# The front of a transformer's attention stage: two layer norms folded into one set of moments, or run one after the other

## The chip, the cores and the metric

The kernel runs on one core of a Trainium2 chip as a single program. The metric is the device time of one execution in microseconds (us). A core has a matrix engine (TensorE, here PE), a vector engine (VectorE, DVE), a scalar engine (ScalarE, ACT), a general engine (GpSimd, POOL) and one that issues transfers (SyncE, SP). They run their own instruction lists and meet only at semaphores. PE writes to PSUM; the others read and write SBUF, and DVE and ACT read PSUM as well.

## The reference

The input x has 8 x 512 tokens of 128 numbers. Three blocks follow: a feed-forward half-block, an RWKV-6 linear-attention block, and the same feed-forward half-block again. Each starts with a plain layer norm; the feed-forward block adds a second one with weights, then attention with 16 heads of 8, a projection, and a layer of 8 experts with one chosen per token.

```python
def _layernorm(x, axis=-1, eps=1e-05):
    m = jnp.mean(x, axis=axis, keepdims=True)
    v = jnp.var(x, axis=axis, keepdims=True)
    return (x - m) / jnp.sqrt(v + eps)

x = x + 0.5 * _L0_ffn_ref(_layernorm(x, axis=-1), ...)      # z = _layernorm(x) is kept: the block adds onto it
x = x + _L0_attn_ref(_layernorm(x, axis=-1), ...)
x = x + 0.5 * _L0_ffn_ref(_layernorm(x, axis=-1), ...)

# inside _L0_ffn_ref, with its own x (= z):
x = x + _msa(_layernorm(x, ln1_w, ln1_b), w_qkv, w_proj)     # norm of a norm
x = x + _moe_mlp(_layernorm(x, ln2_w, ln2_b), gate_w, gate_b, w1, w2)
```

So the start of the feed-forward block needs two arrays: z, the norm of x, and zn, the norm of z. In exact arithmetic zn is x minus its mean, times a second factor that follows from the same variance v: z has variance v/(v+eps), so zn = (x - m) / sqrt(v(1+eps) + eps squared).

## The kernel before

`program` runs a feed-forward block (`ffn(0)`), the recurrence, the second feed-forward block (`ffn(1)`) and a last sum. `ffn` is a chain of stages with a barrier of all engines after each: `qkv_phase`, `attention_phase`, `project_phase`, `route_phase`, `expert_phase`. The change lies in `qkv_phase` alone, which thus runs twice.

`qkv_phase` cuts the 4096 tokens into 8 slices (SL = 8) of 512 tokens; a slice is a tile of 128 partitions x 4 token groups (ST = 4) x 128 channels. For each slice it makes z (kept in z_all for the projection stage) and zn, turns zn over on PE (line 453), scales it with ln1 weights on ACT into hT (line 409), multiplies hT by the q, k and v weights on PE (lines 443 and 447), copies q and k into high parts on ACT (line 405) and the rest into low parts on DVE (line 390), and stores both by DMA (line 337). v is copied to v_all on ACT (line 415).

The order on each engine is written by hand. `pipeline` calls `step(j, i, present)` for j = 0 to 10 (six turns written out, one loop turn with j = 6 and 7, then three more); `present(k)` says that slice j - k exists, i is the parity of j and picks one of two buffers, o = 1 - i is the other. In step j DVE takes the moments of slice j (four bn_stats, four bn_aggr, two small tensor_scalar, lines 354 to 364), writes zn and z of slice j - 1 (eight tensor_scalar of 128 x 128, lines 373 and 375), and the low parts of slice j - 3. POOL raises both factors of a slice to the power -0.5 in one instruction (line 427). PE in step j multiplies slice j - 3 and then turns slice j - 2 over. ACT in step j copies the high parts of slice j - 3, makes hT of slice j - 2 and copies v of slice j - 3.

The class `LayerNorm` (lines 100 to 178) is a helper that the projection stage, the turn stage and the recurrence use already; `qkv_phase` does not use it before the change. Its lines show in the profile of those stages under the names ln_, lnr_ and gn_.

## Time and profile before

| what | value |
|---|---|
| median of 3 runs | 1614.12 us (1612.85 to 1616.95) |
| profiled execution | 1614.12 us, its span 1612.3 us |
| mean granted TensorE clock | 0.865 of full speed |
| busy in the span | PE 1249.0, DVE 1081.1, ACT 867.6, POOL 670.4 us |
| `qkv_phase`, first execution | DVE's first instruction at 5.81 us, its last at 47.26 us |
| `qkv_phase`, second execution | DVE's first instruction at 957.08 us, its last at 999.01 us |

A stage is read from its own stretch of the trace, since the shares of the whole span mix stages with different limits. The start of an instruction and its length are both listed; the next instruction of an engine may start before the one before it has ended, so what an engine pays for an instruction is the distance between starts (its pace), and the length is what a waiting engine sees.

### The profile page before, as it was taken

The page shows a single profiled execution, that of the slowest core. Times are in us where ns is not written, and L with a number is a line of the kernel's source. Part 1 is how long each engine was busy: PE and PEld are TensorE (multiplying, and loading weights), DVE is VectorE, ACT ScalarE, POOL GpSimd, SP SyncE. Part 2 cuts the span into 40 slices and gives each one's busy share as a digit, 9 for nine tenths or more (in the row PEclk, how much of TensorE's full clock was granted, in tenths as well). Part 3 has the DMA queues.
Part 4 walks back from the last instruction along what each step waited for, and adds up shares of the span by engine and source line. Part 5 has one row for each costly group of instructions (what it writes and reads, how often), then busy time and mean ns, then how long its engine had stood idle before and what let it go on. Part 6 is the DMA issues. An engine that isn't in the chain of part 4 may idle for free. (4 is left out here: it accounts for less than half of the span.)

```text
span 1612.3 us, 39108 instructions
## 1 busy us (share of the span) xinstructions
PE 1249.0 (77%) x12568; PEld 692.4 (43%) x12569; DVE 1081.1 (67%) x1594; ACT 867.6 (54%) x1764; POOL 670.4 (42%) x783
## 2 busy tenths in 40 slices
PE   5499999999862197268788746799999999670693
PEld 3244444444361197125455434244444444360593
DVE  8688888888273032758788757888888987261132
ACT  4188888888730154224334314388888888420351
POOL 4323333333333565246566632333333333335462
PEclk9689999999975599589899859699999999765797
DMA  5412434421031121100000005211111110121124
GB/s 187 133 42 77 104 97 101 109 67 43 3 90 32 44 68 41 52 1 3 3 3 2 3 1 218 58 43 55 49 45 54 46 48 29 33 72 39 50 70 117
DMA packets 105591, 94.01 MB, mean 58 GB/s; under 512 B 16665, under 2 KB 77820, under 8 KB 105488
## 3 DMA queue, kind: packets, MB, share of 16 engines
q1 hardware_dynamic: 96656, 82.10, 18.2%
q0 software_dynamic: 4608, 8.44, 1.6%
q10 hardware_dynamic: 4224, 2.10, 0.4%
q8 instruction: 64, 1.05, 0.3%
q14 instruction: 39, 0.32, 0.1%
HBM read 50.56 MB, written 33.63 MB: 52 GB/s over the span
## 5 line engine op out<-in xcount | busy, mean ns | idle before, releaser
L818 DVE TENSOR_REDUCE maxima<-ps 128x2 f32<-128x1024 f32 x512 | 624.1, 1226 | 90.2 <-PE ps L647 85.3
L800 ACT ACTIVATE probs<-ps 128x512 f32<-128x512 f32 x1024 | 553.2, 593 | 89.6 <-PE ps L674 75.5
L647 PE MATMUL ps<-k_stack,q_stack 62*128 62x512 f32 x1024 | 387.2, 477 | 35.4 <-DMA k_stack<-k_split 24.2
L674 PE MATMUL ps<-q_stack,k_stack 64*128 64x512 f32 x1024 | 391.5, 460 | 0.3
L684 PE MATMUL ps<-probs,v_stack 128*32 128x256 f32 x4096 | 328.7, 393 | 1.1 <-ACT probs L800 1.0
L613 POOL TENSOR_TENSOR inv<-o_rows,minus_one 128x16 f32<-128x16 f32 x64 | 186.0, 2906 | 237.5 <-ACT o_rows L781 237.5
L647 PEld LDWEIGHTS ps<-k_stack,q_stack 62*128 62x128 f32 x1024 | 158.2, 193 | 229.5 <-issue 113.2
L674 PEld LDWEIGHTS ps<-q_stack,k_stack 64*128 64x128 f32 x1024 | 159.7, 186 | 16.9 <-issue 6.9
L684 PEld LDWEIGHTS ps<-probs,v_stack 128*32 128x32 f32 x4096 | 81.0, 108 | 172.8 <-issue 112.8
L1167 DVE COPY w_now<-w 128x512 f32 x80 | 34.3, 429 | 147.6 <-issue 78.5
L1148 ACT ACTIVATE xT<-ps,ln_b,ln_w 128x128 f32<-128x128 f32 x80 | 36.6, 458 | 159.8 <-PE ps L1119 158.2
L1119 PE MATMUL ps<-ident,xt 128*128 128x128 f32 x80 | 23.2, 290 | 110.7 <-DMA xt<-sorted 110.5
L1190 POOL DMA_INDIRECT expert_out<-yt,number x80 | 78.8, 985 | 68.8 <-issue 51.5
L1125 PE MATMUL ps<-xT,w_now 128*128 128x128 f32 x640 | 88.3, 283 | 0.0
L1132 PE MATMUL ps<-w,hidT 128*128 x640 | 84.8, 276 | 0.0
L1064 POOL DMA_INDIRECT sorted<-rows,slot x64 | 61.7, 963 | 55.0 <-DVEq L996 36.1
L1125 PEld LDWEIGHTS ps<-xT,w_now 128*128 128x128 f32 x640 | 80.6, 198 | 0.6 <-ACT xT L1148 0.6
L1132 PEld LDWEIGHTS ps<-w,hidT 128*128 128x128 f32 x640 | 78.3, 193 | 0.1
L606 POOL CAST neg_wide<-maxima 128x16 fp32r<-128x16 f32 x64 | 12.6, 196 | 157.7 <-DVE maxima L818 157.7
L1153 ACT ACTIVATE hidT<-ps 128x512 f32<-128x512 f32 x80 | 47.8, 597 | 37.0 <-PE ps L1125 36.1
L1596 POOL TENSOR_TENSOR r_kx<-r_kx,r_k_factor 128x512 f32<-128x512 f32 x48 | 61.6, 1284 | 10.2 <-PE ps L1774 6.9
L1577 POOL TENSOR_TENSOR r_mixed<-r_shift,zT 128x512 f32<-128x512 f32 x40 | 58.3, 1465 | 14.0 <-DVE r_shift L1453 14.0
(207 smaller groups left out, 1685.3 us busy)
## 6 DMA issues: line engine op xcount, KB each, us to landing
q_stack<-q_split SPq DMA_DIRECT2D x256, 64.0 KB
k_stack<-k_split SPq DMA_DIRECT2D x512, 32.0 KB
q_split<-q_parts SPq DMA_DIRECT2D x16, 512.0 KB, 2.8
k_split<-k_parts SPq DMA_DIRECT2D x16, 512.0 KB, 3.6
sorted<-padding SPq DMA_DIRECT2D x10, 516.0 KB, 4.7
xt<-sorted SPq DMA_DIRECT2D x80, 64.5 KB
w<-in_L_ffn_w SPq DMA_DIRECT2D x16, 256.0 KB, 3.2
y_in<-rows SPq DMA_DIRECT2D x16, 256.0 KB, 2.8
```

What stands on the lines that cost most here:

```text
L613: g_.tensor_tensor(inv[:], o_rows[:, :, :, DK], minus_one[:], ALU.pow).then_inc(inv_ready, 1)
L647: mm = t.matmul(psS[:, h, :], qs[g][score_rows(h), h // 2, u * P:(u + 1) * P], ks[g][score_rows(h), h // 2, :], start=True, stop=True)
L674: t.matmul(ring("e", u, n), ks[g][half(h), h // 2, u * P:(u + 1) * P], qs[g][half(h), h // 2, :], start=True, stop=True).then_inc(e_ready, 1)
L684: last = t.matmul(psO[VW * h:VW * (h + 1), here], vs[g][:, u, h, :], probs[u % 2][:, h, here], start=(u == 0 and part == 0), stop=(u == TP ...
L800: a.activation(probs[u % 2][:, h, :], ring("e", u, n), ACT.Exp, scale=float(DK) ** -0.5).then_inc(e_read, 1)
L818: v.tensor_reduce(maxima[i][:, :, pair, u:u + 1], psS[:, 2 * pair:2 * pair + 2, :], AX_X, ALU.max, negate=True).then_inc(s_read, 1)
L1064: pool.indirect_dma_start(xs, bass.IndirectOffsetOnAxis(ap=slot[:, i:i + 1], axis=0), rows[:, i, :], None).then_inc(scattered, 16)
L1125: last = t.matmul(psH[o][:, c * P:(c + 1) * P], w1_now[o][:, c * P:(c + 1) * P], xT[o][:], start=True, stop=True)
L1132: last = t.matmul(psY[i][:, 0:P], hidT[i][:, c, :], s["w2"][:, ds(second_expert, 1), c, :], start=(c == 0), stop=(c == HC - 1))
L1190: pool.indirect_dma_start(ys, bass.IndirectOffsetOnAxis(ap=number[out_slot][:], axis=0), yt[out_slot][:], None, bounds_check=TOK - 1, oob_ ...
L1577: g.tensor_tensor(mixed[f][:], shift[f % 2][:], x, ALU.add).then_inc(mixed_ready.sem, 1)
L1596: g.tensor_tensor(dst[:].rearrange("p (k m) -> p k m", m=m), src[:].rearrange("p (k m) -> p k m", m=m), k_factor[l][:].rearrange("p n two ...
```

## The change

The moments and the ten small steps on DVE go, and so does POOL's one power per slice. In their place stand two instances of `LayerNorm`, one after the other: `lna` makes z from x, `lnb` makes zn from z. Each instance centres on DVE (sum, mean, subtract), squares on ACT, sums the squares and makes the variance on DVE, and raises to the power and scales on POOL. `lnb` works on slice j - 1 in the step in which `lna` works on slice j. PE's waits name `lnb`; its instructions and those of SP stay the same and stand in the same order.

The helper's methods that the changed stage calls (line numbers are the same in both kernels):

```python
    def center(self, vec, n, src, i=0):                                   # DVE, lines 134 to 140
        v.tensor_reduce(self.total[:], src, AX_X, ALU.add).then_inc(self.mean_step, 1)
        vec.wait_ge(self.mean_step, 2 * n + 1)
        v.tensor_scalar(self.mean[:], self.total[:], 1.0 / self.width, None, ALU.mult).then_inc(self.mean_step, 1)
        vec.wait_ge(self.mean_step, 2 * n + 2)
        if not isinstance(n, int) or n >= self.bufs:
            vec.wait_ge(self.done, n - self.bufs + 2)
        v.tensor_tensor(self.centered[i][:], src, self.wide(self.mean[:]), ALU.subtract).then_inc(self.is_centered, 1)
    def squares(self, act, n, i=0):                                       # ACT, line 144
        act.wait_ge(self.is_centered, n + 1)
        self.nc.scalar.activation(self.square[:], self.centered[i][:], ACT.Square).then_inc(self.is_squared, 1)
    def variance(self, vec, n, i=0):                                      # DVE, lines 151 and 153
        ...
        v.tensor_reduce(self.square_sum[:], self.square[:], AX_X, ALU.add).then_inc(self.sum_step, 1)
        vec.wait_ge(self.sum_step, n + 1)
        v.tensor_scalar(self.var[:, i, :], self.square_sum[:], 1.0 / self.width, self.eps, ALU.mult,
                        ALU.add).then_inc(self.var_ready, 1)
    def scale(self, pool, n, dst, i=0, *waits):                           # POOL, lines 159 and 165
        self.power_(pool, n, i)                                           # rstd = var ** -0.5
        wait_apart(pool, self.passed, (self.pool_step, n + 1), *waits)
        self.nc.gpsimd.tensor_tensor(dst, self.centered[i][:], self.wide(self.rstd[:, i, :]), ALU.mult).then_inc(self.done, 1)
```

The diff:

```diff
@@ -310,13 +310,8 @@
             return ctx.semaphore(name)
 
 
-        stats, moments = sb("stats", [P, ST, 6]), sbs("moments", [P, ST, 2])
-        spread, scales, power = sbs("spread", [P, 2, ST]), sbs("scales", [P, 2, ST]), sb("power", [P, 2, ST])
-        stats_made, moments_made, spread_made, scales_made, normed = (
-            sem("stats_made"), sem("moments_made"), sem("spread_made"), sem("scales_made"), sem("normed"))
-        power_set = sem("power_set")
+        lna = LayerNorm(nc, ctx, "lna", ST, EPS, bufs=2)
+        lnb = LayerNorm(nc, ctx, "lnb", ST, EPS, bufs=2)
         zn, hT = sbs("zn", [P, ST, P]), sbs("hT", [P, SW])
         parts = {k: sbs(k + "_parts", [P, SPLITS, SW], F32R) for k in "qk"}
         ones_set, turned, h_ready = sem("ones_set"), sem("turned"), sem("h_ready")
@@ -348,47 +343,24 @@
             def _(vec):
                 v = nc.vector
 
-                def moments_of(j, i):
-                    after(vec, moments_made, j, 1)
-                    for q in range(ST):
-                        v.bn_stats(stats[:, q, :], x_all[:, j * ST + q, :] if isinstance(j, int)
-                                   else x_all[:, ds(j * ST + q, 1), :].rearrange("p a c -> p (a c)")).then_inc(stats_made, 1)
-                    after(vec, normed, j, 2)
-                    for q in range(ST):
-                        vec.wait_ge(stats_made, ST * j + q + 1)
-                        last = v.bn_aggr(moments[i][:, q, :], stats[:, q, :])
-                    last.then_inc(moments_made, 1)
-                    vec.wait_ge(moments_made, j + 1)
-                    after(vec, scales_made, j, 2)
-                    v.tensor_scalar(spread[i][:, 0, :], moments[i][:, :, 1], EPS, None, ALU.add)
-                    v.tensor_scalar(spread[i][:, 1, :], moments[i][:, :, 1], 1.0 + EPS, EPS * EPS, ALU.mult,
-                                    ALU.add).then_inc(spread_made, 1)
-
-                def norm(j, i):
-                    vec.wait_ge(scales_made, j + 1)
-                    after(vec, turned, j, 2)
-                    for q in range(ST):
-                        x = x_all[:, ds(j * ST + q, 1), :].rearrange("p a c -> p (a c)")
-                        z = z_all[:, ds(j * ST + q, 1), :].rearrange("p a c -> p (a c)")
-                        v.tensor_scalar(zn[i][:, q, :], x, moments[i][:, q, 0:1], scales[i][:, 1, q:q + 1],
-                                        ALU.subtract, ALU.mult)
-                        last = v.tensor_scalar(z, x, moments[i][:, q, 0:1], scales[i][:, 0, q:q + 1],
-                                               ALU.subtract, ALU.mult)
-                    last.then_inc(normed, 1)
-
                 def step(j, i, present):
                     o = 1 - i
                     if present(0):
                         if load is not None:
                             after_same_parity(vec, s["x_loaded"][i], j, i)
-                        moments_of(j, i)
+                        lna.center(vec, j, x_all[:, ds(j * ST, ST), :], i)
                     if present(1):
-                        norm(j - 1, o)
+                        lna.wait_done(vec, j - 1)
+                        lnb.center(vec, j - 1, z_all[:, ds((j - 1) * ST, ST), :], o)
                     if present(3):
                         for k in "qk":
                             after(vec, high[k], j, 3)
                             v.tensor_tensor(parts[k][o][:, 1, :], psX[k][o], parts[k][o][:, 0, :].bitcast(F32),
                                             ALU.subtract).then_inc(low[k], 1)
+                    if present(0):
+                        lna.variance(vec, j, i)
+                    if present(1):
+                        lnb.variance(vec, j - 1, o)
 
                 pipeline(vec, SL, 3, step)
 
@@ -403,6 +375,10 @@
                             after(act, made[k], j, 3)
                             after_same_parity(act, stored[k][o], j - 3, o, 2)
                             a.activation(parts[k][o][:, 0, :], psX[k][o], ACT.Copy).then_inc(high[k], 1)
+                    if present(0):
+                        lna.squares(act, j, i)
+                    if present(1):
+                        lnb.squares(act, j - 1, o)
                     if present(2):
                         after(act, turned, j, 2)
                         after(act, made["v"], j, 4)
@@ -421,14 +397,16 @@
                 g = nc.gpsimd
 
                 def step(j, i, present):
+                    o = 1 - i
                     if present(0):
-                        pool.wait_ge(spread_made, j + 1)
-                        after(pool, normed, j, 2)
-                        g.tensor_tensor(scales[i][:], spread[i][:], power[:], ALU.pow).then_inc(scales_made, 1)
-                g.memset(power[:], -0.5).then_inc(power_set, 1)
-                pool.wait_ge(power_set, 1)
+                        lna.scale(pool, j, z_all[:, ds(j * ST, ST), :], i)
+                    if present(1):
+                        free = [] if isinstance(j, int) and j < 3 else [(turned, j - 2)]
+                        lnb.scale(pool, j - 1, zn[o][:], o, *free)
+                lna.start(pool)
+                lnb.start(pool)
                 g.memset(v_all[:, :, :, DK:], 1.0).then_inc(ones_set, 1)
-                pipeline(pool, SL, 0, step)
+                pipeline(pool, SL, 1, step)
 
             @block.tensor
             def _(pe):
@@ -448,7 +426,7 @@
                                             s["w_qkv"][:, 2 * P:], start=True, stop=True)
                         last.then_inc(made["v"], 1)
                     if present(2):
-                        after(pe, normed, j, 2)
+                        lnb.wait_done(pe, j - 2)
                         for q in range(ST):
                             last = t.transpose(psT[i][:, q * P:(q + 1) * P], zn[i][:, q, :], s["ident"][:])
                         last.then_inc(turned, 1)
```

How the instructions stand. DVE before, the turn of step 5 (names: moments, spread and scales are the small arrays of the two factors, parts the high and low parts):

```order
L354 BN_STATS stats<-x_all 128x6 x4
L359 BN_AGGR moments_136<-stats 128x2 x4
L363 TENSOR_SCALAR spread_138<-moments_136 128x4
L364 TENSOR_SCALAR spread_138<-moments_136 128x4
L373 TENSOR_SCALAR zn_148<-x_all,moments_135,scales_139 128x128
L375 TENSOR_SCALAR z_all<-x_all,moments_135,scales_139 128x128
...
L390 TENSOR_TENSOR q_parts_152<-ps,q_parts_152 128x512
L390 TENSOR_TENSOR k_parts_154<-ps,k_parts_154 128x512
```

The pair of lines 373 and 375 stands four times there. DVE now, the same step:

```order
L134 TENSOR_REDUCE lna_total<-x_all 128x4
L136 TENSOR_SCALAR lna_mean<-lna_total 128x4
L140 TENSOR_TENSOR lna_centered_142<-x_all,lna_mean 128x512
L134 TENSOR_REDUCE lnb_total<-z_all 128x4
L136 TENSOR_SCALAR lnb_mean<-lnb_total 128x4
L140 TENSOR_TENSOR lnb_centered_158<-z_all,lnb_mean 128x512
L358 TENSOR_TENSOR q_parts_172<-ps,q_parts_172 128x512
L358 TENSOR_TENSOR k_parts_174<-ps,k_parts_174 128x512
L151 TENSOR_REDUCE lna_square_sum<-lna_square 128x4
L153 TENSOR_SCALAR lna_var<-lna_square_sum 128x4
L151 TENSOR_REDUCE lnb_square_sum<-lnb_square 128x4
L153 TENSOR_SCALAR lnb_var<-lnb_square_sum 128x4
```

Both low parts now stand between the centring and the sums of squares, and the second reduction reads z, which another engine writes. On POOL one turn now holds four instructions in the place of one power of 128x8:

```order
L159 TENSOR_TENSOR lna_rstd<-lna_var,lna_power 128x4
L165 ISA
L165 TENSOR_TENSOR z_all<-lna_centered_142,lna_rstd 128x512
L159 TENSOR_TENSOR lnb_rstd<-lnb_var,lnb_power 128x4
L71 REGISTER_ALU
L165 TENSOR_TENSOR zn_168<-lnb_centered_158,lnb_rstd 128x512
```

Both wide multiplications read and write SBUF, and z of slice j is written ahead of zn of slice j - 1. On ACT the two squares stand behind the high parts and ahead of hT:

```order
L377 ACTIVATE q_parts_172<-ps 128x512
L377 ACTIVATE k_parts_174<-ps 128x512
L144 ACTIVATE lna_square<-lna_centered_142 128x512
L144 ACTIVATE lnb_square<-lnb_centered_158 128x512
L385 ACTIVATE hT_171<-ps,ln_b,ln_w 128x512
L391 ACTIVATE v_all<-ps 128x64x8
```

The two high parts and hT had no instruction between them before.

## Rows read from the trace of the kernel before

**Rows 1.** Windows: stretch us, length, busy us (instructions) of PE, PEld, DVE, ACT, POOL; PEclk, DMA.

```profile
5.00:52.00 47.00, 29.31 (x128) 18.30 (x128) 36.93 (x160) 21.06 (x33) 14.80 (x10) 1.00 0.62 218
...
446.00:500.00 54.00, 34.22 (x190) 31.46 (x191) 36.35 (x73) 15.36 (x24) 16.37 (x16) 0.69 0.24 69
```

**Rows 2.** Timeline, DVE mid-stage: start us, length us, engine, line, operation, tiles, [idle before].

```profile
28.24 0.86 DVE L354 BATCH_NORM_STATS2 stats<-x_all 128x6 f32<-128x128 f32 x4
...
31.62 0.68 DVE L390 TENSOR_TENSOR q_parts<-ps,q_parts 128x512 fp32r<-128x512 f32 x1
...
32.82 0.86 DVE L354 BATCH_NORM_STATS2 stats<-x_all 128x6 f32<-128x128 f32 x4
```

**Rows 3.** Timeline, PE of the same steps.

```profile
27.89 1.98 PE L443 MATMUL ps<-hT,w_qkv 128*128 128x512 f32 x4 [0.87 <-ACT hT L409]
...
30.60 0.60 PE L453 MATMUL ps<-ident,zn 128*128 128x128 f32 x4
```

**Rows 4.** Timeline, the stage's start (DVE, then PE).

```profile
5.81 0.87 DVE L354 BATCH_NORM_STATS2 stats<-x_all 128x6 f32<-128x128 f32 x4 [0.97 <-DMA x_all<-in_L_attn_x]
...
11.23 1.11 PE L453 MATMUL ps<-ident,zn 128*128 128x128 f32 x4 [11.23 <-DVE z_all L375]
...
13.21 3.78 PE L443 MATMUL ps<-hT,w_qkv 128*128 128x512 f32 x4 [0.87 <-ACT hT L409]
...
18.06 0.60 PE L453 MATMUL ps<-ident,zn 128*128 128x128 f32 x4
```

**Rows 5.** Timeline, the end of the stage and the second execution's ends.

```profile
43.14 0.60 PE L453 MATMUL ps<-ident,zn 128*128 128x128 f32 x4
...
47.26 0.69 DVE L390 TENSOR_TENSOR k_parts<-ps,k_parts 128x512 fp32r<-128x512 f32 x1 [0.17 <-ACT k_parts L405]
...
957.08 0.87 DVE L354 BATCH_NORM_STATS2 stats<-x_all 128x6 f32<-128x128 f32 x4 [1.31 <-PEq L63]
...
999.01 0.69 DVE L390 TENSOR_TENSOR k_parts<-ps,k_parts 128x512 fp32r<-128x512 f32 x1 [0.17 <-ACT k_parts L405]
```

**Rows 6.** Timeline, one pass of the helper in the projection stage (DVE, ACT, POOL).

```profile
449.47 0.69 DVE L134 TENSOR_REDUCE ln_total<-x 128x4 f32<-128x512 f32 x1
...
450.19 0.17 DVE L136 TENSOR_SCALAR ln_mean<-ln_total 128x4 f32<-128x4 f32 x1
...
450.40 0.69 DVE L140 TENSOR_TENSOR ln_centered<-x,ln_mean 128x512 f32<-128x512 f32 x1
...
451.12 0.63 ACT L144 ACTIVATE ln_square<-ln_centered 128x512 f32<-128x512 f32 x1 [0.92 <-DVE ln_centered L140]
...
452.50 0.17 DVE L153 TENSOR_SCALAR ln_var<-ln_square_sum 128x4 f32<-128x4 f32 x1
...
452.59 0.69 DVE L942 TENSOR_TENSOR x<-z_all,ps 128x512 f32<-128x512 f32 x1
...
452.76 1.01 POOL L159 TENSOR_TENSOR ln_rstd<-ln_var,ln_power 128x4 f32<-128x4 f32 x1 [10.81 <-DVE ln_var L153]
...
453.94 1.04 POOL L165 TENSOR_TENSOR normed<-ln_centered,ln_rstd 128x512 f32<-128x512 f32 x1 [0.18 <-POOL ln_rstd L159]
```

**Rows 7.** Timeline, DVE beside POOL's scaling, three places.

```profile
454.03 0.97 DVE L136 TENSOR_SCALAR ln_mean<-ln_total 128x4 f32<-128x4 f32 x1
...
480.42 1.04 POOL L165 TENSOR_TENSOR normed<-ln_centered,ln_rstd 128x512 f32<-128x512 f32 x1 [0.29 <-POOL ln_rstd L159]
...
480.60 1.41 DVE L140 TENSOR_TENSOR ln_centered<-x,ln_mean 128x512 f32<-128x512 f32 x1
...
1426.73 1.04 POOL L165 TENSOR_TENSOR normed<-ln_centered,ln_rstd 128x512 f32<-128x512 f32 x1 [0.34 <-POOL ln_rstd L159]
...
1427.11 0.69 DVE L134 TENSOR_REDUCE ln_total<-x 128x4 f32<-128x512 f32 x1
```

**Rows 8.** Source lines 159 and 1596: count, shortest/median/longest ns, first and last start, forms.

```profile
L159 POOL TENSOR_TENSOR lnr_rstd<-lnr_var,lnr_power x8: 1006/1377/1557, 651.3 to 680.2; 128x4 f32<-128x4 f32 x8
...
L1596 POOL TENSOR_TENSOR r_kx<-r_kx,r_k_factor x48: 1041/1290/1605, 715.3 to 933.1; 128x512 f32<-128x512 f32 x48
```


## The prediction

> **What bounds the stage now.** I read the busy time by stretch first, then the timeline of the two `qkv_phase` executions, then the projection stage, because it runs the very helper that the change puts in. The attention stage is separated by a barrier and its lists don't change, so the question is how much later each of the two stages ends.
>
> The first execution keeps DVE busy for 36.93 us, PE for 29.31, ACT for 21.06 and POOL for 14.80 of 47 us [rows 1]. The reader is to see that DVE is nearly full in mid-stage: from the statistics of one slice to those of the next it takes 32.82 - 28.24 = 4.58 us with no gap [rows 2]. Yet DVE isn't what ends the stage. PE turns a slice over at 30.60 and, three slices later, the last one at 43.14: (43.14 - 30.60)/3 = 4.18 us per slice [rows 3, 5]. This is a ring of PE and ACT (q and k, v, turning, hT, again q and k, where PE sat 0.87 us idle on hT). DVE started ahead by some slices and only eats up its lead. From DVE's first instruction to the end of its last one the stage takes 47.26 + 0.69 - 5.81 = 42.14 us, the second time 999.01 + 0.69 - 957.08 = 42.62 us [rows 4, 5]. So a DVE step of up to about 4.6 us is free, and all above it shows, as long as the start isn't later too.
>
> **The change, part by part.** *Removed from DVE, per step:* bn_stats, bn_aggr, the two small ones and eight tensor_scalar, which is 4.58 less the two low parts. Two low parts take 32.82 - 31.62 = 1.20 us, 0.60 each [rows 2], so 3.38 us go.
>
> *Added to DVE, per step,* by the pace of the helper's own instructions in the projection stage [rows 6]: reduction to mean 450.19 - 449.47 = 0.72, mean to subtraction 0.21, the subtraction 0.60 (the pace of the low parts, the same kind and size): 1.53 us to centre one array. The sum of squares is the same reduction, 0.72, and the variance 452.59 - 452.50 = 0.09: 0.81 us. Two arrays: 2 x (1.53 + 0.81) = 4.68 us. With the low parts DVE has 4.68 + 1.20 = 5.88 us of work per step. That is above both 4.58 and the ring's 4.18: DVE becomes the bound of the stage, in mid-stage by 1.70 us a slice against PE's pace.
>
> *A stall of DVE beside POOL.* POOL now runs a 128x512 multiplication twice per step. The projection stage shows what this does to DVE: the 128x4 mean, 0.17 us long elsewhere, took 0.97 when it started at 454.03, 0.09 us into POOL's scaling of 453.94, and ended just after it [rows 6, 7]. The subtraction took 1.41 instead of 0.69 when it started at 480.60, 0.18 us into a scaling; a reduction at 1427.11, inside a scaling of 1426.73, kept its 0.69. So the helper's small means and its subtractions wait for a running scaling, and reductions don't. The Trainium skill says why (SBUF — State Buffer, on the port pair that DVE and GpSimd share): the pair is an exclusive lock, taken by tensor_scalar and by operations with two SBUF inputs, never by tensor_reduce, and one whose other input is in PSUM stays out of it; the low parts are of that last kind. By this rule the sum below stands as it is; if the low parts were held too it would gain about 0.4 us a step.
>
> Where it strikes, laid out from the start of the variance of slice j (time 0): the power starts at 0.26, the scaling at 1.44 and ends at 2.48 [rows 6]. DVE goes on with the other sum of squares (0.09 to 0.90), the reduction of slice j + 1 (0.90), and its mean comes at 1.62, inside the scaling: it ends at about 2.50 instead of 1.79, so 0.71 us are lost. z of slice j lands at 2.48 and DVE asks for it at 3.10, so that wait is covered, by 0.6 us. POOL's second power starts at about 2.6 and takes 1.0 to 1.4 us (the turn stage, where subtractions run beside it, has 1.377 as the median [rows 8]), so the second scaling wants to start between 3.8 and 4.2. The mean of lnb is at 3.83 and its subtraction at 4.04. Whoever comes first wins: if the subtraction does, the scaling runs beside the low parts and costs nothing; if the scaling does, DVE loses another 0.7 to 0.9 us. I take one stall and count the second as a rival: 5.88 + 0.71 = 6.6 us per step.
>
> *POOL* has 2 x (1.01 to 1.4 + 0.2 + 1.04) = 4.5 to 5.3 us of work in 6.6, so it is no bound. *ACT* gets two squares of 0.63 [rows 6], and they run while it would wait for PE. *SP* issues the same stores in the same order.
>
> *The start.* From the first reduction to the first variance 452.50 - 449.47 = 3.03 us, and z(0) is scaled 2.48 later [rows 6], 5.5 to 5.8 since DVE's subtraction of slice 1 stands in the way. Centring z(0) takes till 7.3, then comes the variance of slice 1 at 8.05. The step with no low parts adds 5.88 - 1.20 + 0.71 = 5.4: variance of slice 2 at 13.45. Five steps of 6.6 to slice 7: 46.5.
>
> *The end.* z(7) lands 2.48 later (49.0), its centring takes 1.53, the low parts of slice 5 1.20, the sum of squares 0.72: variance at 52.4, zn(7) at 54.9. From turning the last slice to the end of its low part is 47.26 + 0.69 - 43.14 = 4.81 us [rows 5]: 59.7. Against 42.14 and 42.62 that is 17.6 and 17.1 us more, together 34.7.
>
> *The clock.* This holds at full clock. The start of the stage shows the lower level: q and k took 3.78 us instead of 1.98, turning 1.11 instead of 0.60, and the first ring 18.06 - 11.23 = 6.83 us [rows 3, 4]. At that level the ring alone is longer than DVE's step. zn(0) comes at about 12.9, seven rings of 6.9 later (a little of the squares added) it is 61.2, and the end costs (13.21 + 3.78 - 11.23) + 1.4 for high and low part = 7.1: 68.3, so 8.6 us more per stage. Which is it? Now PE has 4.18 - 0.87 = 3.31 us of work in 4.18 and the first stage is granted 1.00 [rows 1, 3]; after, it has 3.31 in 6.6 (0.50). The projection stage, with 34.22 of 54 us busy (0.63, much of it at the lower level), was granted 0.69 [rows 1]. So the stage should move between 1.2 and 2.4 GHz, as that one does. I take the middle, 4.3 us per stage.
>
> **Sum.** 34.7 + 8.6 = 43.3 us on the profiled execution of 1614.12 us (span 1612.3), which is also the median of the runs: 1657 us.
>
> **Rivals.**
> *A: no stall.* DVE has its 5.88 and nothing else, because POOL's scaling falls on reductions. For it: reductions are untouched [rows 7]. Against: the mean stands 0.18 us behind the scaling's start by paces that all come from rows. Six steps of 0.71 less, twice: 1657 - 8.5 = 1648 us; at full clock throughout, 1640.
> *B: DVE and POOL hold each other up on both passes.* For: the two candidates are within 0.2 us of each other, and POOL's multiplications in the recurrence take 1.29 instead of 1.04 us beside DVE [rows 8]. Against: in the projection stage the scaling itself stays at 1.04. Six steps of 0.9 more, twice: 1657 + 11 = 1668 us.
> *C: the lower clock holds all through.* Then PE and ACT are the bound with 6.9 us per slice, and it makes no difference what DVE loses. For: PE waits in each step. Against: at that level PE has about 6 us of work in 6.9, and such density raised the clock at 18 us [rows 3, 4]. 34.7 + 2 x 8.6 = 52: 1666 us.
> *D: not slower.* The wide passes cost DVE much less in this stage than in the projection stage, so that the PE and ACT ring goes on at 4.18. This decides once six wide passes, 1.20 of low parts and 0.6 of small ones fit in 4.18, at 0.40 us each or less. Even then zn(0) comes later: at 11.1 with the rows' lengths (two chains of 3.03 + 2.48), about 9 with passes of 0.35, against 11.23 - 5.81 = 5.4 now [rows 4], and that is paid unless PE gets back the 2.65 us that its first ring loses to the lower clock. 3.6 - 2.65 = 1 us per stage, give or take: 1612 to 1618 us. Nothing in the rows has a wide pass under 0.60, so 1 in 50.
>
> **Numbers.** Forecast (one stall, mixed clock) 0.55; A 0.13; B 0.16; C 0.14; D 0.02. The likeliest gives 1657, with its own range from 1649 to 1664. The range for 8 in 10 reaches into A on one side and past B and C on the other: 1642 to 1673. A measurement of this kernel can tell about 0.3% (5 us) from no change. A, B and C are all slower by far more; D is mostly inside it: faster 0.01, same 0.01, slower 0.98.
>
> **What would show it.** Right: the first low part of one slice and the next stand about 6.6 us apart on DVE; the mean of lna (line 136) has lengths near 0.9 in mid-stage and the reductions stay at 0.69; the stage is 17 to 26 us longer each time and the attention stages have the same length as before; POOL has idle time in every step. Wrong: a step of 5.9 (A), or of 7 and more with DVE gaps or long subtractions (B), PE without idle time and a granted clock of 0.50 (C), or an attention stage that changes by over 3 us, which no term here holds.

## The result: 2.7% slower, with two holds in most steps where one was forecast

The changed kernel takes 1659.3 us as the median of 4 runs (1655.2 to 1661.3), the kernel before 1614.7 us on the same chip. The ratio is 1.0272, with an interval of 1.0247 to 1.0298. The forecast was 1657 us. A "hold" is here an instruction of DVE that stands still because POOL runs one of its own. The number came out close, but in good part by luck: DVE's step was undersized by 0.6 us and a last ring of PE was left out, which makes 9.2 us too little, and the lower clock was oversized by 6.9. The profiled execution took 1658.94 us.

The head of the page of the changed kernel:

```profile
span 1657.1 us, 39131 instructions
...
PE 1257.0 (76%) x12568; PEld 695.4 (42%) x12569; DVE 1119.1 (68%) x1466; ACT 886.2 (53%) x1796; POOL 709.8 (43%) x833
```

Busy times over the span hardly tell the story: DVE has 38 us more, ACT 19, POOL 39, in a span that is 44.8 us longer. The windows tell where. Columns as in [rows 1]; first the three stretches of the changed kernel:

```profile
5.00:76.00 71.00, 36.36 (x128) 21.19 (x128) 54.02 (x96) 30.27 (x49) 34.36 (x36) 0.90 0.40 144
104.00:464.00 360.00, 354.02 (x3199) 144.40 (x3195) 294.24 (x241) 302.78 (x607) 128.10 (x154) 0.99 0.28 72
976.00:1046.00 70.00, 35.76 (x132) 20.83 (x131) 54.99 (x97) 28.87 (x48) 34.69 (x35) 0.77 0.32 120
```

and 360 us of the attention stage in the kernel before:

```profile
80.00:440.00 360.00, 355.64 (x3199) 145.00 (x3199) 294.58 (x241) 302.58 (x607) 127.24 (x153) 0.99 0.28 72
```

In equal stretches of the attention stage PE, DVE and ACT have the same number of instructions and the same busy times to 0.5%; the stage only starts later. From the end of the first `qkv_phase` to the start of the second the changed kernel takes 1.8 us less than the one before, and behind the second 1.2 us more. The rest of the difference, and so nearly all of it, lies in the two executions of `qkv_phase`. Their ends in the changed kernel, to be set beside [rows 4, 5]:

```profile
5.68 0.69 DVE L134 TENSOR_REDUCE lna_total<-x_all 128x4 f32<-128x512 f32 x1 [0.71 <-DMA x_all<-in_L_attn_x]
...
62.32 3.68 PE L421 MATMUL ps<-hT,w_qkv 128*128 128x512 f32 x4 [0.87 <-ACT hT L385]
63.13 1.04 POOL L165 TENSOR_TENSOR zn<-lnb_centered,lnb_rstd 128x512 f32<-128x512 f32 x1 [0.20 <-POOL lnb_rstd L159]
66.72 0.60 PE L431 MATMUL ps<-ident,zn 128*128 128x128 f32 x4
...
70.84 0.69 DVE L358 TENSOR_TENSOR k_parts<-ps,k_parts 128x512 fp32r<-128x512 f32 x1 [0.17 <-ACT k_parts L377]
...
978.86 0.69 DVE L134 TENSOR_REDUCE lna_total<-x_all 128x4 f32<-128x512 f32 x1 [1.31 <-PEq L63]
...
1036.60 1.04 POOL L165 TENSOR_TENSOR zn<-lnb_centered,lnb_rstd 128x512 f32<-128x512 f32 x1 [0.20 <-POOL lnb_rstd L159]
1038.49 0.60 PE L431 MATMUL ps<-ident,zn 128*128 128x128 f32 x4
...
1042.61 0.69 DVE L358 TENSOR_TENSOR k_parts<-ps,k_parts 128x512 fp32r<-128x512 f32 x1 [0.17 <-ACT k_parts L377]
```

The first stage takes 70.84 + 0.69 - 5.68 = 65.85 us against 42.14, the second 1042.61 + 0.69 - 978.86 = 64.44 against 42.62. That is 23.7 and 21.8 us more, 45.5 together; with the 1.8 less and the 1.2 more that is the span's 44.8 to within 0.2.

One step in mid-stage, DVE and POOL together, from the timeline of the changed kernel:

```profile
26.85 0.17 DVE L153 TENSOR_SCALAR lna_var<-lna_square_sum 128x4 f32<-128x4 f32 x1
...
27.10 1.01 POOL L159 TENSOR_TENSOR lna_rstd<-lna_var,lna_power 128x4 f32<-128x4 f32 x1 [2.82 <-DVE lna_var L153]
27.65 0.17 DVE L153 TENSOR_SCALAR lnb_var<-lnb_square_sum 128x4 f32<-128x4 f32 x1
27.72 0.68 DVE L134 TENSOR_REDUCE lna_total<-x_all 128x4 f32<-128x512 f32 x1
28.28 1.04 POOL L165 TENSOR_TENSOR z_all<-lna_centered,lna_rstd 128x512 f32<-128x512 f32 x1 [0.18 <-POOL lna_rstd L159]
28.44 0.91 DVE L136 TENSOR_SCALAR lna_mean<-lna_total 128x4 f32<-128x4 f32 x1
29.28 1.01 POOL L159 TENSOR_TENSOR lnb_rstd<-lnb_var,lnb_power 128x4 f32<-128x4 f32 x1
29.38 0.69 DVE L140 TENSOR_TENSOR lna_centered<-x_all,lna_mean 128x512 f32<-128x512 f32 x1
29.99 0.68 DVE L134 TENSOR_REDUCE lnb_total<-z_all 128x4 f32<-128x512 f32 x1
30.49 1.04 POOL L165 TENSOR_TENSOR zn<-lnb_centered,lnb_rstd 128x512 f32<-128x512 f32 x1 [0.20 <-POOL lnb_rstd L159]
30.70 0.85 DVE L136 TENSOR_SCALAR lnb_mean<-lnb_total 128x4 f32<-128x4 f32 x1
...
32.20 0.68 DVE L358 TENSOR_TENSOR q_parts<-ps,q_parts 128x512 fp32r<-128x512 f32 x1
...
39.63 0.68 DVE L358 TENSOR_TENSOR q_parts<-ps,q_parts 128x512 fp32r<-128x512 f32 x1
```

Both means are held here. The mean of lna starts 0.16 us into POOL's scaling of z and ends at 29.35, 0.03 us after it; the mean of lnb starts 0.21 us into the scaling of zn and ends at 31.55, 0.02 us after it. The reductions at 27.72 and 29.99 are still running when the same two scalings start, and keep 0.68. The first low parts start at 24.94, 32.20, 39.63, 46.31, 53.72, 59.76, 64.96 and 69.99: the steps in mid-stage are 7.26, 7.43, 6.68 and 7.41 us, where 6.6 was forecast. The last three distances belong to the end of the stage. The short step is the one in which DVE got ahead:

```profile
45.49 0.17 DVE L136 TENSOR_SCALAR lnb_mean<-lnb_total 128x4 f32<-128x4 f32 x1
...
45.72 1.57 POOL L165 TENSOR_TENSOR zn<-lnb_centered,lnb_rstd 128x512 f32<-128x512 f32 x1 [0.64 <-POOL lnb_rstd L159]
```

Here the mean and the start of the subtraction (45.70) came before the scaling, and the scaling paid instead, 1.57 us instead of 1.04. The low parts at 46.31 and 46.91 stand beside it and take 0.68 each. DVE got ahead because POOL left 0.64 us before this scaling, where it leaves 0.18 to 0.29 before the others up to there; what it waited for the trace doesn't say. The second stage has such a place too: POOL leaves 0.47 us before the scaling at 1001.92, the mean of lna slips past, and the subtraction behind it is held instead, 1.51 us. Its steps are 6.66, 7.41, 7.41 and 7.41. So in both stages one step of four came out as forecast, with one hold.

Over the whole kernel, from the tiles' summary (line, operation, count, shortest/median/longest ns):

```profile
L136 DVE TENSOR_SCALAR lna_mean<-lna_total x16: 170/912/1016, 6.4 to 1023.3; 128x4 f32<-128x4 f32 x16
...
L136 DVE TENSOR_SCALAR lnb_mean<-lnb_total x16: 170/824/920, 12.1 to 1032.4; 128x4 f32<-128x4 f32 x16
L140 DVE TENSOR_TENSOR lnb_centered<-z_all,lnb_mean x16: 691/692/693, 12.3 to 1032.6; 128x512 f32<-128x512 f32 x16
```

The median of both means is the held one. No subtraction of lnb was ever held. What the means, and the one subtraction of lna, take above 0.17 and 0.69 us adds up to 8.2 us in the first stage and 8.5 in the second. So the holds are some 17 of the 45.5 us; most of the rest is DVE's own longer list and the longer way to the first and the last slice. POOL waited in the first stage for DVE's variance of lna eight times, up to 2.8 us and 19.1 us in all, so it isn't the bound.

### The profile page after: what moved, and what is told of

The parts are those of the page before. It is cut to its first block and busy times, and to the rows that moved or that the text cites. A ratio compares the mean times of both kernels' runs of the same rounds, so it can differ in the third digit from the quotient of the medians.

```text
span 1657.1 us, 39131 instructions
## 1 busy us (share of the span) xinstructions
PE 1257.0 (76%) x12568; PEld 695.4 (42%) x12569; DVE 1119.1 (68%) x1466; ACT 886.2 (53%) x1796; POOL 709.8 (43%) x833
## 6 DMA issues: line engine op xcount, KB each, us to landing
xt<-sorted SPq DMA_DIRECT2D x80, 64.5 KB, 1.8
```

## The experiments

Two theories of the step stood against each other after the result. By the first, DVE has 5.88 us of own work and the rest is its waiting beside POOL's wide scaling. By the second, a part of the step is PE at the lower clock, and ACT late with it, which PE shows in half of its rings (q and k 3.78 and 3.68 us instead of 1.98). The first four runs take one of the suspects away at a time. The kernel before was run beside each, and ratios are to it. Outside the two `qkv_phase` stages, where no run changes an instruction, the profiled executions of all the kernels here take between 1521.9 and 1530.0 us; so where a total differs by a few us, the length of the stage itself is the better witness.

**Scalings narrowed.** Both scalings in `qkv_phase` write 8 of 128 columns; z and zn hold a constant, preset at the stage's start, elsewhere. DVE's instructions and all waits stay.

```diff
+        few = 8
+        self.nc.gpsimd.tensor_tensor(dst[:, :, 0:few], self.centered[i][:, :, 0:few],
+                                     self.rstd[:, i, :].unsqueeze(2).broadcast_to([P, self.tiles, few]),
+                                     ALU.mult).then_inc(self.done, 1)
```

> The changed kernel, but both scalings of POOL in the qkv stage (line 165 there) cover 8 of each 128 columns, 128x32 instead of 128x512; the rest of z and zn is a constant. Theory P (DVE's means and subtractions are held for as long as a POOL scaling runs, twice a step): the lengths of both means fall to about 0.17 us, the DVE step from 7.2 to 5.9-6.1 us, and with the two short scalings in the head and in the tail each stage gets about 10 us shorter: 1637 to 1642 us. Rival Q (the step is long because PE falls to the lower clock and ACT with it is late, not because of POOL): the step stays near 7 us, only the shorter scalings in head and tail are saved, 1650 to 1654 us.

Measured: 1641.6 us, ratio 1.0177 (1.0148 to 1.0206). The timeline and the tile's summary of this kernel:

```profile
29.68 0.68 DVE L366 TENSOR_TENSOR q_parts<-ps,q_parts 128x512 fp32r<-128x512 f32 x1
...
35.57 0.68 DVE L366 TENSOR_TENSOR q_parts<-ps,q_parts 128x512 fp32r<-128x512 f32 x1
...
L136 DVE TENSOR_SCALAR lnb_mean<-lnb_total x16: 170/170/171, 13.5 to 1017.1; 128x4 f32<-128x4 f32 x16
```

The step is 5.89, and 5.87 and 5.88 for the next two. No mean of lnb is longer than 171 ns. So 5.88 us is what DVE's list costs with nobody in its way, to the hundredth what was added up from the projection stage's paces, and the 1.32 us above it (a mean step of 7.20) are the holds. The kernel is 15 to 18 us faster than the changed one (by the ratios, and by the medians), out of 44.6. That isn't the holds alone: the short scalings also shorten the way to the first and the last slice, and the presets on POOL hold DVE's first mean for 2.46 us. But it is close to the 17 us that the held instructions of the changed kernel add up to.

**Scalings replaced by a memset.** The same, with a memset of 128x512 to a tile that nobody reads in place of each scaling: does a POOL instruction that reads nothing hold DVE as well?

```diff
+        self.nc.gpsimd.memset(self.unused[:], 0.5).then_inc(self.done, 1)
```

> The changed kernel, but each of POOL's two scalings in the qkv stage is a memset of 128x512 to a tile nobody reads (about 1.01 us by the memset at the stage's start); z and zn are constants. It asks what a POOL instruction must do to hold DVE. P1 (the length counts, whatever it does): means of 0.8-0.9 us, a step of 7.2 us, 1655 to 1660 us. P2 (only one that reads SBUF holds DVE): means of 0.17, a step of 5.9-6.1 us, about 6 x 1.25 us less per stage, 1643 to 1647 us. P3 (the write side holds the means but not the subtractions): means of 0.8-0.9 and subtractions never above 0.7, the same time as P1 within 2 us.

Measured: 1645.7 us, ratio 1.0197 (1.0167 to 1.0228). Its timeline:

```profile
5.41 3.51 POOL L412 MEMSET z_all<- 128x4096 f32 x1 [3.19 <-POOLq L272]
...
6.52 2.42 DVE L137 TENSOR_SCALAR lna_mean<-lna_total 128x4 f32<-128x4 f32 x1
8.86 1.01 POOL L414 MEMSET zn<- 128x512 f32 x2
8.98 0.69 DVE L141 TENSOR_TENSOR lna_centered<-x_all,lna_mean 128x512 f32<-128x512 f32 x1
...
40.56 0.52 POOL L171 MEMSET lna_unused<- 128x512 f32 x1 [0.15 <-POOL lna_rstd L160]
40.78 0.33 DVE L137 TENSOR_SCALAR lna_mean<-lna_total 128x4 f32<-128x4 f32 x1
```

A write alone is enough: the mean of the first slice, 0.17 us of work, was held for 2.42 us until 8.94, the end of the preset memset (8.92). In mid-stage the memset took only 0.52 us, half of what was assumed from another memset of the kernel, so the mean was held 0.33 instead of 0.9 and the steps were 6.42, 6.25, 6.24 and 6.23. So the total lies in the range of P2 (only an instruction that reads SBUF holds DVE), but P2 is wrong: the means were held by a memset, which reads nothing, and only the memset was shorter than assumed. The subtraction at 8.98 starts 0.12 us into the presets of zn and keeps its 0.69 us, and the second stage repeats it. So P3 holds in its mechanism: a memset holds the means and not the subtractions. The Trainium skill (SBUF — State Buffer, Who interferes with whom) counts tensor_scalar among the operations that can take the port pair that DVE shares with GpSimd, and has an operation with two SBUF inputs contend only with a GpSimd instruction that reads SBUF. Both agree with these rows: 2.42 and 0.33 us instead of 0.17 for the means, 0.69 for the subtraction.

**Low parts moved behind the variances.** The only edit is the order on DVE, so the means come later by 1.20 us after the variance that starts POOL's chain.

```diff
                         lnb.center(vec, j - 1, z_all[:, ds((j - 1) * ST, ST), :], o)
+                    if present(0):
+                        lna.variance(vec, j, i)
+                    if present(1):
+                        lnb.variance(vec, j - 1, o)
                     if present(3):
```

> The changed kernel with the two low parts of a step moved behind both variances on DVE; nothing else. The work is the same. P: the first scaling now runs beside the other sum of squares and the low parts, which it does not hold, so the mean of lna is 0.17 us long; the second scaling still meets the mean of lnb, at its end (about 0.4-0.5 us instead of 0.9). Step 6.1-6.3 us instead of 7.2, about 6 us less per stage: 1645 to 1650 us. Rival Q (clock or data arriving late): no change of the step, 1656 to 1661 us.

Measured: 1648.5 us, ratio 1.0214 (1.0185 to 1.0242). Its timeline:

```profile
33.73 1.04 POOL L165 TENSOR_TENSOR z_all<-lna_centered,lna_rstd 128x512 f32 x1 [0.29 <-POOL lna_rstd L159]
...
34.97 0.17 DVE L136 TENSOR_SCALAR lna_mean<-lna_total 128x4 f32<-128x4 f32 x1
...
36.00 1.04 POOL L165 TENSOR_TENSOR zn<-lnb_centered,lnb_rstd 128x512 f32<-128x512 f32 x1 [0.27 <-POOL lnb_rstd L159]
...
36.50 0.57 DVE L136 TENSOR_SCALAR lnb_mean<-lnb_total 128x4 f32<-128x4 f32 x1
```

Now the scaling of z starts beside a low part and runs beside the reduction of lna (34.26), which both stay at 0.68, and the mean of lna at 34.97 comes after its end. The mean of lnb is still caught, but half-way: 0.57 instead of 0.85. (In the step of 6.61 us it is 0.93, where POOL again leaves 0.64 us before the scaling.) The steps are 6.06, 6.28, 6.61 and 6.22. The same instructions in another order give back 9 to 11 us (by the ratios, and by the medians). That is the clearest sign that the place of an instruction against POOL's scaling, not its kind alone, was part of the cost.

**PE kept busy.** Sixteen more turnings of the identity per slice on PE, into the tile that is overwritten right after, to see what the lower clock costs.

```diff
+                        for _w in range(16):
+                            t.transpose(psT[i][:, (_w % ST) * P:(_w % ST + 1) * P], s["ident"][:], s["ident"][:])
                         lnb.wait_done(pe, j - 2)
```

> The changed kernel with 16 extra turnings of the identity on PE per slice, in PE's idle time ahead of its wait for zn (about 2.2 us at 2.4 GHz); they write a PSUM bank that the real turning overwrites. It asks what the lower clock costs. P: granted clock near 1.0 in the stage, DVE's steps unchanged at 7.2, and only the tail gains (turning of the last slice no longer waits for q and k at the lower level: 2.5 us in the first stage, up to 1 in the second): 1655 to 1658 us. Rival Q (the clock sets the step): the step falls to 6.6 or less and the total to 1645-1650 us. If the extra work itself is in the way: above 1661 us.

Measured: 1662.4 us, ratio 1.0304 (1.0276 to 1.0332): not the 1655 to 1658 of its theory, but where the extra work was to be in the way. Its window in mid-stage:

```profile
35.00:41.00 6.00, 5.06 (x32) 3.86 (x32) 5.83 (x10) 3.28 (x7) 3.81 (x4) 1.00 0.34 128
```

The granted clock is 1.00 there, the 2.4 GHz level, and DVE's steps are 7.26, 7.43, 6.68 and 7.41 all the same, to the hundredth those of the changed kernel. One of its rings still ran at the lower level (q and k 3.20 us at 49.27), but the next run was granted 1.00 from 32 to 68 us, and its steps are 7.26, 7.44, 6.68 and 7.41. So the clock isn't in the step, and the second theory falls for mid-stage. What it does at the end stayed open, because the sixteen turnings before the last slice (1.91 us) were themselves in the way of the last turning, which came 61.2 us after DVE's first instruction (67.26 - 6.07) where the changed kernel has 61.0 (66.72 - 5.68). So the kernel was run again without them before the last slice:

```diff
-                        for _w in range(16):
+                        for _w in range(0 if isinstance(j, int) and j == SL + 1 else 16):
```

> The changed kernel with 16 extra turnings of the identity on PE for each slice but the last, so that the clock is kept up and the last turning isn't delayed by them, as it was in e_warm. Theory (the lower clock costs only in the tail, where the last turning waits for the q and k of slice 6): DVE's steps stay as they are (7.26, 7.43, 6.68, 7.41 in the profile of after), the last turning comes 2 us sooner in the first stage, and up to 1 us in the second: 1655 to 1658 us where after has 1659. Rival (the tail isn't set by the clock): no change, 1658 to 1662 us.

Measured: 1659.0 us, ratio 1.0261 (1.0241 to 1.0282), not to be told from the changed kernel, and so the total lies with the rival. The stages tell more. The window from 60 to 68 us, of the changed kernel:

```profile
60.00:68.00 8.00, 5.66 (x20) 3.12 (x20) 3.19 (x6) 3.60 (x6) 2.79 (x3) 0.79 0.51 198
```

and of this one, with its last turning:

```profile
60.00:68.00 8.00, 5.48 (x24) 3.33 (x25) 3.18 (x6) 4.56 (x8) 2.78 (x3) 1.00 0.65 242
...
65.02 0.60 PE L433 MATMUL ps<-ident,zn 128*128 128x128 f32 x4
```

With 1.00 instead of 0.79 granted, q and k of slice 6 take 1.98 instead of 3.68 us, the last turning comes at 65.02 instead of 66.72, and the first stage ends 1.7 us earlier. The second stage stays as long as it was (64.5 against 64.4), since there the last steps ran at full clock in the changed kernel already: q and k took 1.99 at 1035.78. So in the profiled executions the lower clock costs 1.7 us in the two stages together, where the forecast has 8.6. The total doesn't show it, because the rest of this kernel took 3.2 us more than the rest of the changed one.

**Was PE's ring the bound before?** Two kernels from the old one, with the old statistics. In the first, DVE gets two more reductions of 128x512 per step:

```diff
+                        for e in range(2):
+                            v.tensor_reduce(extra[e][:], x_all[:, ds(j * ST, ST), :], AX_X, ALU.add)
```

> The kernel before with two more reductions of 128x512 on DVE in each step of the qkv stage, into tiles nobody reads (0.60-0.72 us of pace each, 1.2-1.44 per step, never held by POOL). DVE's step becomes 5.8-6.0 us, the length of the changed kernel's step without its stalls, with none of its longer head and tail and no scaling on POOL. Theory: DVE's end moves by eight times 1.2-1.44 us, less the lead of 3.6 us that it has now at the last slice: 6 to 8 us per stage, 1625 to 1630 us. Rival (the stage has more slack, or the loss is not DVE's step): below 1620 us.

Measured: 1627.4 us, ratio 1.0097 (1.0081 to 1.0114). DVE's step went from 4.58 to 5.76 us (the statistics of slices start at 28.88 and 34.64), and the stages from 42.14 and 42.62 to 49.3 and 50.5 us, 7.1 and 7.9 more: six or seven steps of the 1.18 us added. Not all of this is DVE: at the end of the stages ACT waited 3.6 and 3.2 us for the store of an earlier q before it could write the next, and in the first the last turning comes 5.07 us after the one before instead of 4.18. Even so, beyond the first slices nearly all that DVE gets above its 4.58 shows. In the second, DVE does less; z isn't computed but preset:

```diff
-                        v.tensor_scalar(zn[i][:, q, :], x, moments[i][:, q, 0:1], scales[i][:, 1, q:q + 1],
-                                        ALU.subtract, ALU.mult)
-                        last = v.tensor_scalar(z, x, moments[i][:, q, 0:1], scales[i][:, 0, q:q + 1],
+                        last = v.tensor_scalar(zn[i][:, q, :], x, moments[i][:, q, 0:1], scales[i][:, 1, q:q + 1],
                                                ALU.subtract, ALU.mult)
```

> The kernel before with DVE's four tensor_scalar that write z left out of each step of the qkv stage (z is a constant): DVE has about 1.03 us less of work per step, 3.55 instead of 4.58. Theory R (the stage before ends by the ring of PE and ACT, 4.18 us per slice, and DVE's work up to about 4.6 is free): no change beyond the first slice, -1 to -4 us in all, 1609 to 1613 us. Rival (DVE bounds the stage already before): eight times 1.03 us less per stage, 1597 to 1599 us.

Measured: 1617.3 us, ratio 1.0026 (1.0013 to 1.0039). PE's timeline:

```profile
41.49 0.60 PE L452 MATMUL ps<-ident,zn 128*128 128x128 f32 x4
...
45.67 0.60 PE L452 MATMUL ps<-ident,zn 128*128 128x128 f32 x4
```

The turnings are still 4.18 us apart, as in [rows 3, 5], with only 3.55 us of DVE work per step. Less DVE work gives nothing, which confirms the ring. That the kernel became 0.3% slower was not expected. The stages are 2.6 and 1.0 us longer: the preset memset of 3.5 us on POOL stands ahead of the first powers, and the first turning comes at 12.88 instead of 11.23.

**Opening the ring.** If PE and ACT bound the old stage, turning the next slice before multiplying the last should help. PE and ACT of the old kernel get that order:

```diff
@@ tensor
+                    if present(2):
+                        after(pe, normed, j, 2)
+                        for q in range(ST):
+                            last = t.transpose(psT[i][:, q * P:(q + 1) * P], zn[i][:, q, :], s["ident"][:])
+                        last.then_inc(turned, 1)
                     if present(3):
```

> The kernel before with only the order of PE and ACT in a step changed: PE turns slice j-2 over before it multiplies slice j-3, and ACT makes hT of slice j-2 before the high parts of slice j-3. No instruction more or less. Theory R: the ring (q and k, turning, hT, again q and k) is open, the last turning comes when DVE has written zn of the last slice (39.5 us in the profile of before) and not at 43.1; 3 to 3.6 us less per stage: 1607 to 1609 us. Rival (ACT and PE now wait for each other elsewhere): within 3 us of before.

Measured: 1615.1 us, ratio 1.0006 (0.9993 to 1.0019), no gain where 3 to 3.6 us per stage were expected. From the timelines of PE and ACT:

```profile
37.43 0.66 PE L442 MATMUL ps<-ident,zn 128*128 128x128 f32 x4 [1.31 <-DVE z_all L375]
...
46.35 0.60 ACT L410 ACTIVATE q_parts<-ps 128x512 fp32r<-128x512 f32 x1 [1.78 <-DMA q_split<-q_parts]
```

The turnings now wait for DVE and stand 4.58 us apart (the one before is at 32.85), which is DVE's own step. The last one comes at 40.68, 2.5 us earlier. Between it and its own multiplication PE has slice 6 to multiply, so that starts only 0.8 us earlier (43.78 instead of 44.61). And then ACT waits for the stores: 1.8 us until the store of an earlier q has freed the tile for the last high part, and 0.65 us more for k (1.85 and 0.66 in the second stage). In the kernel before no high part waits for a store. So the last low part ends at 48.92, 1.0 us later than before. DVE is right behind the ring, and the stores are right behind both, so the ring alone is worth nothing. Then both were eased: the same order, and z made by ACT, with a small operation on DVE for the shift.

```diff
+                    if present(1):
+                        after(act, shifted, j, 1)
+                        for q in range(ST):
...
+                            last = a.activation(z, x, ACT.Identity, bias=shift[o][:, q:q + 1], scale=scales[o][:, 0, q:q + 1])
+                        last.then_inc(z_made, 1)
```

> The order of f_ring, and z written by ACT (four activations of 128x128 per slice with a scale and a shift per token) instead of by DVE; DVE gets one more small instruction of 128x4 per step. DVE's step falls from 4.58 to about 3.7 us, ACT's rises to about 3.7-4.0, PE has 3.3. Theory: the stage runs at about 3.8 us per slice from the first turning on, 5 us less per stage than before: 1602 to 1606 us. Rival (with the ring open DVE's lead didn't matter, or ACT is now too full with activations of 0.4 us and more): no better than f_ring, 1607 to 1612 us.

Measured: 1605.4 us, ratio 0.9954 (0.9939 to 0.9969): faster than both kernels. Its timelines of PE and ACT:

```profile
28.86 0.66 PE L452 MATMUL ps<-ident,zn 128*128 128x128 f32 x4 [0.39 <-DVE zn L374]
...
32.51 0.66 PE L452 MATMUL ps<-ident,zn 128*128 128x128 f32 x4 [0.38 <-DVE zn L374]
...
31.14 0.81 ACT L406 ACTIVATE hT<-ps,ln_b,ln_w 128x512 f32<-128x512 f32 x1
...
34.77 0.82 ACT L406 ACTIVATE hT<-ps,ln_b,ln_w 128x512 f32<-128x512 f32 x1
```

The turnings stand 3.65 us apart, and the stages take 37.6 and 37.5 us. In mid-stage DVE and ACT both run without a gap: DVE's statistics start 3.65 us apart (26.37 and 30.02), ACT's hT 3.63. PE waits for DVE there; when DVE has nothing more to normalize, ACT goes on at its pace (the next hT at 38.41) and sets the end. So the two are the next bound together, and one store is just behind (the last high part of k waits 0.67 us for one). Last, z by ACT with the old order on PE and ACT:

> The kernel before with z written by ACT as in f_ringz (four activations of about 0.4 us a slice), but with the old order of PE and ACT. It tells which half of f_ringz brought the gain. Theory R (the ring of 4.18 us per slice is the bound of before): turnings stay 4.2 us apart or a little more, no gain, 1612 to 1617 us, so that f_ringz needs both halves. Rival (DVE's relief alone did it): 1604 to 1608 us.

Measured: 1612.8 us, ratio 0.9982 (0.9969 to 0.9995), with turnings 4.18 us apart again (34.74, 38.92, 43.10). Its difference is below what a measurement of this kernel can tell, and its stages take 42.2 and 42.0 us, 0.6 less than before in all. Neither half brings the gain alone: in the stages the ring's order loses 1.7 us, ACT's z gains 0.6, and both together gain 9.7 (7 to 9 in the totals).

## Why the prediction held, and where three of its terms did not

**DVE becomes the bound with 5.88 us of work.** Right to the hundredth, by the run with narrowed scalings (5.87 to 5.89). The paces of the projection stage [rows 6] carried over to this stage unchanged, and rival D, which needed wide passes of 0.40 us, falls.

**The first hold, 0.71 us.** Right in place and size: the mean of lna takes 0.91 us, 0.74 above its 0.17 (up to 1.02 in later steps). Rival A falls. The low parts, which the prediction took to stay out of it, keep 0.68 beside a scaling (46.31, 46.91).

**"Whoever comes first wins", taken as one hold.** This is the step that failed. The forecast let POOL's second power start at about 2.6 us after the variance and last 1.0 to 1.4, so that the second scaling would start between 3.8 and 4.2 and the mean of lnb at 3.83 be first. In the trace the power starts at 29.28 - 26.85 = 2.43, right as the scaling of z ends, and 0.10 us before the subtraction that the held mean had delayed. So it isn't stretched: 1.01 us, at the lower of the two bounds. The scaling starts at 30.49 - 26.85 = 3.64, the mean at 3.85. The hold itself decides its own sequel: the mean of lna is released by the end of the scaling, and by then POOL is at its next instruction. In 3 of the 4 mid-stage steps of each stage POOL wins, and each time DVE loses about 0.7 us more. Without the first hold the mean of lnb would come at 3.1 us by the same rows, ahead of the scaling at 3.64; that is worked out, not run. This is rival B in its mechanism, with a smaller price per step than its 0.9.

**The start.** The variance of slice 1 came at 7.9 us (8.05 forecast), that of slice 2 at 13.9 (13.45), where the second hold enters for the first time. The variance of slice 7 came at 49.9 in the first stage and 50.2 in the second, against 46.5: five steps of 7.2 instead of 6.6 and the 0.5 before.

**The end.** This term was mis-sized. From there to zn(7) it took 8.6 us (8.4 forecast), and from the last turning to the end 4.81, as forecast. Between them stands something the sum left out: PE wasn't free for the last turning. At full clock this costs 0.85 us, since the last two zn come only 3.43 us apart (60.74 and 64.17, and 1034.21 and 1037.64 in the second stage) and PE's ring needs 4.18. The ring, idle through the middle of the stage, bounds it again for its last turn.

**The clock, 4.3 us per stage.** The levels were read rightly, since PE moves between 1.2 and 2.4 GHz in both stages (0.90 and 0.77 granted over the windows). The price was not: 1.7 us in the first stage and nothing in the second. A ring at 1.2 GHz (6.83 us by [rows 4]) fits into DVE's 7.2 us step, so in mid-stage it costs nothing. In the forecast's own step of 6.6 it would not quite have fitted, so this error hangs in part on the one before. But no row stood for the middle between "nothing" and "all rings". Here only the ring after DVE's last step shows. Rival C, PE as the bound, falls with it.

The sum in these terms: 34.7 as forecast, + 7.5 for the second hold (3.6 and 3.9 at zn(7), small differences included), + 1.7 for PE's last ring in two stages, + 1.7 for the clock = 45.6, against 45.5 measured in the two stages. The forecast had 34.7 + 8.6 = 43.3. Of what would show it right, the mean near 0.9, the reductions at 0.69, 17 to 26 us per stage, the unchanged attention and POOL's idle time all came; the distance of 6.6 did not, and by its own words 7 and more was the mark of rival B. So the range and the verdict held, and the mechanism that came true is the one that had 0.16. A reader with the second hold on the books and the forecast's clock would have said 1665 us.

## What to carry to other kernels

Before moving work from one engine to another, find the ring that bounds the stage and how much the next engine has to spare: here 4.18 us against DVE's 4.58 and a lead of a few slices, so an addition to DVE soon showed (1.18 us per step gave 7 to 8 us per stage), and a gain needed both eased. Then look for what comes next: the stores held ACT as soon as the ring was open. When DVE shares a stage with wide POOL instructions, lay both lists out on one time axis from a common event and put reductions and PSUM-reading operations beside POOL's wide ones; moving the low parts alone was worth 9 to 11 us here. And once an engine is held, lay out the next events again from the moment it is released: by the times above, the first hold moved DVE and POOL into step, and that made the second.

## What the runs showed that had not been expected

The length of a held mean has nothing to do with its own size: an instruction on 128x4 elements took 2.42 us beside a memset of 3.51, and it ended 0.02 us after the memset. A contiguous memset of 128x512 took 0.52 us, where a strided one of the same kernel had suggested 1.0.

POOL's power of 128x4 and DVE's subtraction of 128x512 meet in either order. In nearly every step of the changed kernel the power comes first (29.28) and the subtraction 0.10 us later, and neither is longer for it (1.01 and 0.69). The variance of lnb, a tensor_scalar like the means, starts 0.55 us into the other power (27.65) and keeps its 0.17. In the run with narrowed scalings the subtraction comes first and the power is 0.36 us longer; from its two timelines:

```profile
39.31 0.69 DVE L140 TENSOR_TENSOR lna_centered<-x_all,lna_mean 128x512 f32<-128x512 f32 x1
```

```profile
39.49 1.37 POOL L159 TENSOR_TENSOR lnb_rstd<-lnb_var,lnb_power 128x4 f32<-128x4 f32 x1 [0.24 <-issue]
```

The changed kernel has this order once, in its second stage: the power that starts beside the held subtraction (1002.92) takes 1.45 us. So a running power did not hold DVE, while a running subtraction did hold the power. The Trainium skill (SBUF — State Buffer, SBUF: two separate sides) says that whichever starts first has the shared pair for the whole instruction. The scalings of 1.04 us behave so (0.91 and 0.85 us for means of 0.17); the power, whose 1.01 us go to 4 elements per partition, does not, and here the measurement decides. Why it doesn't, these runs don't tell.
